# Routing in pairs of batches, earlier first norms, and preparations for the expert stage moved into the time of the last scatters

### What is the reference?

```
x = H                                             # 16 x 256 tokens of 128 numbers
x = x + attention(layernorm(x))                   # 16 heads of 8, linear: phi = elu + 1
    q, k = phi(q), phi(k); kv = k^T v; out = (q kv) / clip(q . sum(k))
    out = layernorm(out W_proj^T + b) * gamma + beta + (its input)
x = x + ffn(layernorm(x))
    logits = flat @ Wr                            # 8 experts
    top1 = the best expert; w = softmax of the two best logits
    out = w_top1 * (gelu(flat @ W1[top1]) @ W2[top1])     # 128 -> 512 -> 128
```

### Which lines change?

- GROUPS are pairs of batches up to batch 13, then two single batches; they were two triples, four pairs and two singles. So the first scatter comes at step 9 instead of 10, and every following one a step earlier. At the step of the last batch (b6 == NB - 1) GpSimd does its scatters ahead of the inverse root of that batch instead of behind it.
- The statistics of the first norm are taken by the table STATISTICS, for two batches in each of the steps 6, 7, 8 and 10; the last three batches share one norm, and all norms are done by step 10, where the last was at step 14.
- The restored residual (`restore`) and the addition of beta move one step ahead, and the constants of `more_constants` one step back.
- Between the passes ScalarE copies W1 for tiles 1 and 3 and VectorE for tiles 0 and 2 before the tiles are read, and ScalarE runs one Gelu on a single column there.
- TensorE's filler matmuls between the passes are 7, 7, 7 and 5, released by the expert table, by the scatters of the last two batches and by the last landing; they were 11, released by the table alone.
- In the first four steps of the second pass VectorE takes the new tile's statistics ahead of normalising the tile before; the tanh for the gate comes a step later, behind the copy of the transposed tile.

```diff
-    GROUPS = [(0, 3), (3, 6), (6, 8), (8, 10), (10, 12), (12, 14), (14, 15), (15, 16)]
+    GROUPS = [(b, b + 2) for b in range(0, NB - 2, 2)] + [(NB - 2, NB - 1), (NB - 1, NB)]
     PT = TB * max(hi - lo for lo, hi in GROUPS)
     GROUP_OF_LAST = {hi - 1: n for n, (lo, hi) in enumerate(GROUPS)}
     assert GROUPS[-1][1] == NB
 
-    NORMS = [(0, 1), (1, 2), (2, 3)] + [(b, min(b + 2, NB)) for b in range(3, NB, 2)]
+    NORMS = [(0, 1), (1, 2), (2, 3), (3, 5), (5, 7), (7, 9), (9, 11), (11, 13), (13, NB)]
+
+    STATISTICS = {0: (0, 1), 1: (2,), 2: (3,), 3: (4,), 4: (5,), 5: (6,), 6: (7, 8), 7: (9, 10),
+                  8: (11, 12), 9: (13,), 10: (14, 15)}
...
-        BUSY_AT_START, BUSY_BEFORE_XN, BUSY_BETWEEN = 6, 7, 11
+        BUSY_AT_START, BUSY_BEFORE_XN, BUSY_BETWEEN, BUSY_BEFORE_TILES = 6, 7, 7, 5
...
-        def norm_of(last):
-
-            return next((n for n, (lo, hi) in enumerate(NORMS) if hi - 1 == last), None)
+        def norms_after(s):
+
+            return [n for n, (lo, hi) in enumerate(NORMS) if hi - 1 in STATISTICS.get(s, ())]
...
-                b5, b6 = at(5), at(6)
+                b4, b6 = at(4), at(6)
+
+                def scatters_of_step():
+                    for n, b in SCATTERS[s]:
+                        if b == GROUPS[n][0]:
+                            pool.wait_ge(S["pos_done"], n + 1)
+                            pool.wait_ge(S["diff_done"], n + 1)
+                            pool.sem_inc(S["passed_gate"], 1)
+                        if b >= NB - 2:
+                            pool.sem_inc(S["last_rows_leave"], 1)
+                        for t in range(TB):
+                            scatter(b, t)
+                if b6 == NB - 1:
+                    scatters_of_step()
                 if b6 is not None:
...
-                if s == 4:
+                if s == 5:
                     more_constants()
-                for n, b in SCATTERS[s]:
-                    if b == GROUPS[n][0]:
-                        pool.wait_ge(S["pos_done"], n + 1)
-                        pool.wait_ge(S["diff_done"], n + 1)
+                if b6 != NB - 1:
+                    scatters_of_step()
...
+                if b4 is not None:
+                    if b4 == 0:
+                        pool.wait_ge(S["affine_in"], 32)
+                    if b4 >= 4:
+                        pool.wait_ge(S["x1_done"], b4 - 3)
                         pool.sem_inc(S["passed_gate"], 1)
-                    for t in range(TB):
-                        scatter(b, t)
-                if b5 is not None:
-                    if b5 == 0:
-                        pool.wait_ge(S["affine_in"], 32)
-                    if b5 >= 4:
-                        pool.wait_ge(S["x1_done"], b5 - 3)
-                        pool.sem_inc(S["passed_gate"], 1)
-                    pool.wait_ge(S["xx_done"], b5 + 1)
-                    g.tensor_tensor(resid[:, b5 % 4, :, :], xx[:, b5 % 2, :, :],
+                    pool.wait_ge(S["xx_done"], b4 + 1)
+                    g.tensor_tensor(resid[:, b4 % 4, :, :], xx[:, b4 % 2, :, :],
                                     beta_b[:, :].unsqueeze(1).to_broadcast([P, TB, D]), ALU.add)\
                      .then_inc(S["resid_done"], 1)
-                for n in (norm_of(0), norm_of(1)) if s == 0 else (norm_of(s + 1),):
...
+                for n in norms_after(s):
+                    lo, hi = NORMS[n]
...
             pe.wait_ge(S["table_done"], 1)
+
             keep_busy(BUSY_BETWEEN, bank[3][:, :])
+            for b in (1, 2):
+                pe.wait_ge(S["last_rows_leave"], b)
+                keep_busy(BUSY_BETWEEN, bank[3][:, :])
+            pe.wait_ge(S["scattered"], 16 * NB * TB)
+            keep_busy(BUSY_BEFORE_TILES, bank[3][:, :])
...
+            def restore(b):
+
+                act.wait_ge(S["xn_done"], b + 1)
+                act.wait_ge(S["grow1_done"], normalised_for(b) + 1)
+                if b >= 2:
+                    act.wait_ge(S["resid_done"], b - 1)
+                for t in range(TB):
+                    i = a.activation(xx[:, b % 2, t, :], xn[:, b % 4, t, :], ACT.Identity,
+                                     bias=moments1[:, b, t, 0:1], scale=grow1[:, b, t:t + 1])
+                i.then_inc(S["xx_done"], 1)
...
+                if s >= 7 and b3 is not None:
+                    restore(b3)
...
+                if s < 7 and b3 is not None:
+                    restore(b3)
...
+            load_w1(1)
+            load_w1(3)
+            act.wait_ge(S["pool_const"], 2)
+            a.activation(table_taker[:, :], ident[:, 0:1], ACT.Gelu)
...
-                if t3 in TRIPLE_OF_LAST:
-                    n = TRIPLE_OF_LAST[t3]
+                if t4 in TRIPLE_OF_LAST:
+                    n = TRIPLE_OF_LAST[t4]
...
-                if t3 is not None and t3 % 2 == 1:
+                if t3 is not None and t3 % 2 == 1 and t3 >= W1_SLOTS:
...
-                ahead = s + 1 if 1 <= s < NB - 1 else None
+                ahead = STATISTICS.get(s, ()) if s >= 1 else ()
...
-                if ahead is not None:
-                    statistics(ahead)
+                for b in ahead:
+                    statistics(b)
                 if n is not None:
                     dve.wait_ge(S["logits_done"], n + 1)
                     v.tensor_reduce(top1[:, 0:pt], logits[:, 0:pt, :], AX.X, ALU.max).then_inc(S["top1_done"], 1)
-                if s >= 3 and norm_of(s) is not None:
-                    normalise(norm_of(s))
+                for k in norms_after(s - 1) if s >= 3 else ():
+                    normalise(k)
...
             load_w1(0)
+            load_w1(2)
 
             def step(s, at):
                 t0, t2, t5, t8 = at(0), at(2), at(5), at(8)
-                if s in NORM_IN:
-                    t = NORM_IN[s]
+
+                def normalise_tile(t):
                     dve.wait_ge(S["rstd3_done"], TRIPLE_OF[t] + 1)
                     if t >= 3:
                         dve.wait_ge(S["got_in_ps"], t - 2)
                     v.tensor_scalar(got_n[:, t % 3, :], got[:, t, 0:D], moments3[:, t, 0:1], rstd3[:, t:t + 1],
                                     ALU.subtract, ALU.mult).then_inc(S["got_n_done"], 1)
+                def tile_statistics():
+                    dve.wait_ge(got_in[t0 % UT], 16 * (t0 // UT + 1))
+                    v.bn_stats(stat3[:, t0 % 2, :], got[:, t0, 0:D]).then_inc(S["stats3_done"], 1)
+
+                def tile_moments():
+                    dve.wait_ge(S["stats3_done"], t0 + 1)
+                    dve.sem_inc(S["passed_gate"], 1)
+                    v.bn_aggr(moments3[:, t0, :], stat3[:, t0 % 2, :]).then_inc(S["moments3_done"], 1)
+
+
+                first = s <= 3
+                if first:
+                    tile_statistics()
+                    tile_moments()
+                if s in NORM_IN:
+                    normalise_tile(NORM_IN[s])
                 if t8 is not None:
                     dve.wait_ge(S["gate_done"], TRIPLE_OF[t8] + 1)
                     dve.wait_ge(S["y_in_ps"], t8 + 1)
                     v.scalar_tensor_tensor(done[:, t8, :], y_ps[t8 % 2], gate[:, t8:t8 + 1], got[:, t8, 0:D],
                                            ALU.mult, ALU.add).then_inc(S["done_ready"], 1)
...
-                if t0 is not None:
-                    dve.wait_ge(got_in[t0 % UT], 16 * (t0 // UT + 1))
-                    v.bn_stats(stat3[:, t0 % 2, :], got[:, t0, 0:D]).then_inc(S["stats3_done"], 1)
+                if t0 is not None and not first:
+                    tile_statistics()
...
-                if t2 is not None and t2 % 2 == 0 and t2 >= 2:
+                if t0 is not None and not first:
+                    tile_moments()
+                if t2 is not None and t2 % 2 == 0 and t2 >= W1_SLOTS:
```

More of the change, by code:

```diff
@@ L105, in build @@
         pad_rows = sb("pad_rows", [P, ROW])
-        neg_half = sb("neg_half", [P, 2 * TB])
+        neg_half = sb("neg_half", [P, 3 * TB])
         x_sb = sb("x_sb", [P, NB, SEQ])
@@ L121, in build @@
         pos = sb("pos", [P, NB, TB], I32)
-        stat1 = sb("stat1", [P, 2, TB, 6])
+        stat1 = sb("stat1", [P, 4, TB, 6])
         xn = sb("xn", [P, 4, TB, D])
@@ L179, in build @@
         done = sb("done", [P, NT, D])
+        table_taker = sb("table_taker", [P, 1])
         bank_0, banks_kv = ps("bank_0", [P, 512]), ps("banks_kv", [P, 1024])
@@ L221, in build @@
             "n_chosen_done", "ranks_in_ps", "pos_sel_done", "seen_done", "pos_done",
-            "padding_in", "scattered", "counts_in_ps", "table_step", "table_done",
+            "padding_in", "last_rows_leave", "scattered", "counts_in_ps", "table_step", "table_done",
             "stats3_done", "moments3_done", "eps3_added", "rstd3_done", "gap_done", "tanh_done", "gate_done",
@@ L434, in step @@
                      .then_inc(S["resid_done"], 1)
-                for n in (norm_of(0), norm_of(1)) if s == 0 else (norm_of(s + 1),):
[L436 to L444, removed]
+                for n in norms_after(s):
```

(24 more changed lines are left out.)

### What did one profiled run look like?

One profiled execution on the slowest core, in us unless ns is written; L12 is line 12 of the kernel. 1 busy time (PEld: TensorE's weight loads), 2 busy tenths in 40 slices (PEclk: granted clock), 3 DMA queues, 4 the chain that ended last, 5 costly groups with the idle time before them and its releaser, 6 DMA issues.

```text
span 200.7 us, 4713 instructions
## 1 busy us (share of the span) xinstructions
PE 164.0 (82%) x1169; PEld 138.4 (69%) x1169; DVE 134.3 (67%) x619; ACT 115.8 (58%) x345; POOL 130.4 (65%) x186
## 2 busy tenths in 40 slices
PE   5868999999999999740710689999999999999910
PEld 2357777877667787520200479999999999999910
DVE  3778889989899899998301465676676576674110
ACT  4788899898887897420000175665666566566400
POOL 4563943578878877887751333767867676787640
PEclk9999999999999999998585559999999999999995
DMA  3999230000001001101111222322212220001000
GB/s 100 302 447 423 102 100 0 2 30 28 27 27 31 27 28 30 40 32 35 53 53 40 56 64 59 94 75 72 72 54 75 67 69 36 39 22 44 34 4 0
DMA packets 10137, 14.50 MB, mean 72 GB/s; under 512 B 2217, under 2 KB 8235, under 8 KB 9726
## 3 DMA queue, kind: packets, MB, share of 16 engines
q1 hardware_dynamic: 7328, 9.16, 14.1%
q0 software_dynamic: 2416, 4.77, 6.9%
q10 hardware_dynamic: 366, 0.27, 0.5%
HBM read 9.42 MB, written 5.22 MB: 73 GB/s over the span
## 4 chain that ended last, share of the span: by engine, by line
PE 44%; POOL 19%; issue 13%; DVE 11%; DMA 4%; ACT 3%; SPq 1%; POOLq 1%; ACTq 0%; DVEq 0%
PE bank L639 18%; POOL expert_rows L394 10%; PE bank L629 9%; PE banks_kv L629 9%; POOL resid L432 3%; POOL rstd L404 2%; DMA x_sb<-x 2%; POOL rstd L443 2%; PE banks_kv L546 1%; DVE stat L850 1%; DMA expert_rows<-rows,pos 1%; DVE rows L956 1%; PE banks_kv L623 1%; PE bank L623 1%; PE banks_proj L602 1%
## 5 line engine op out<-in xcount | busy, mean ns | idle before, releaser
L461 POOL DMA_INDIRECT out<-done,got x39 | 39.5, 1012 | 12.5 <-issue 9.8
L639 PE MATMUL bank<-w_sb,hid 128*128 x312 | 42.2, 280 | 0.0
L639 PEld LDWEIGHTS bank<-w_sb,hid 128*128 128x128 f32 x312 | 38.8, 196 | 0.4 <-issue 0.3
L394 POOL DMA_INDIRECT expert_rows<-rows,pos x32 | 32.1, 1002 | 9.1 <-issue 8.5
L1090 DVE SCALAR_TENSOR_TENSOR done<-bank,gate,got 128x128 f32<-128x128 f32 x39 | 13.6, 348 | 15.9 <-PE bank L639 15.7
L629 PE MATMUL banks_kv<-got_T,w_tile 128*128 128x128 f32 x160 | 22.4, 286 | 0.3 <-ACT got_T L758 0.3
L629 PE MATMUL bank<-got_T,w_tile 128*128 128x128 f32 x152 | 21.1, 284 | 0.8 <-ACT got_T L758 0.8
L629 PEld LDWEIGHTS banks_kv<-got_T,w_tile 128*128 128x128 f32 x160 | 20.6, 202 | 0.5 <-ACT got_T L758 0.5
L629 PEld LDWEIGHTS bank<-got_T,w_tile 128*128 128x128 f32 x152 | 19.3, 199 | 1.2 <-ACT got_T L758 1.2
L754 ACT ACTIVATE hid<-banks_kv 128x512 f32<-128x512 f32 x20 | 11.9, 597 | 11.8 <-PE banks_kv L629 11.8
L602 PE MATMUL banks_proj<-wpj,attnT 128*128 128x265 f32 x64 | 18.7, 386 | 0.0
(11 more groups left out here) (169 smaller groups left out, 400.8 us busy)
## 6 DMA issues: line engine op xcount, KB each, us to landing
w_sb<-w SPq DMA_DIRECT2D x2, 2048.0 KB, 15.3
got<-expert_rows SPq DMA_DIRECT2D x39, 65.0 KB, 1.9
x_sb<-x SPq DMA_DIRECT2D x1, 1024.0 KB, 8.5
out<-done,got POOLq DMA_INDIRECT x39
expert_rows<-pad_rows POOLq DMA_DIRECT2D x1, 520.0 KB, 5.7
x_sb<-x SPq DMA_DIRECT2D x1, 512.0 KB, 6.4
expert_rows<-rows,pos POOLq DMA_INDIRECT x32, 2.4
x_sb<-x SPq DMA_DIRECT2D x2, 128.0 KB, 3.6
```

The source lines that it names most:

```text
L394: g.indirect_dma_start(out=rows_dram, in_=rows[:, b, t, :], out_offset=bass.IndirectOffsetOnAxis(ap=pos[:, b, t:t + 1], axis=0), in_offset ...
L461: g.indirect_dma_start(out=out, out_offset=bass.IndirectOffsetOnAxis(ap=got[:, t9, TOKEN:TOKEN + 1].bitcast(I32), axis=0), in_=done[:, t9, ...
L639: mm = t_.matmul(y_ps[h], hid[:, h, c, :], w2_sb[:, bass.ds(expert * HID + P * c, P)], start=c == 0, stop=c == CH - 1)
```

### What were the times without the change?

| what | value |
|---|---|
| time, median of 3 | 203.26 us (202.7 to 204.04) |
| the profiled execution's own time | 202.42 us |
| its span | 200.7 us |
| PE busy, share of the span | 164.0 us, 82% |
| DVE | 134.3 us, 67% |
| POOL | 130.4 us, 65% |
| ACT | 115.8 us, 58% |

### What was predicted before the run?

GpSimd was taken to limit the first pass's end, and TensorE the second pass after its start. 203.26 us less 3.3 (first pass) and 5.5 (second pass's start) gave 194.5 us, range 191 to 198.5; faster 0.93.

### Did it help?

Faster: a run takes 3.4% less time than it did.

| | before | after |
|---|---|---|
| time, median | 203.63 us (202.7 to 204.04, 4 runs) | 196.0 us (195.72 to 197.26, 4 runs) |
| ratio | | 0.966 (95% interval 0.962 to 0.970) |
| the profiled execution's own time | 202.42 us | 195.88 us |
| its span | 200.7 us | 194.2 us |
| DVE / POOL / ACT busy | 134.3 / 130.4 / 115.8 us | 133.5 / 130.6 / 116.1 us |

A forecast was written before the change was run, and what follows sets the result against it.

The forecast's parts named there:

- GpSimd bounds the end of the first pass, and an earlier start of the scatters comes out at the end: End of first pass: with scatters a step earlier, six of ten are left after the last inverse root, saving 5.1 us.
- The two scatters ahead of the last root hold it up by 1.8 us: End of first pass: GpSimd needs some 6 us from one root to the next, against about 4.1, giving back 1.8 us.
- Two batches' statistics in a step cost 1 to 2 us, about what GpSimd gains without first norms: Middle of first pass, TensorE and VectorE nearly full: paired statistics and one more group cost 1 to 2 us, offset on GpSimd.
- The first pass saves 3.3 us: Whole first pass: earlier scatters save 5.1 us, the held-up root gives back 1.8 us, so 3.3 us are saved.
- The start of the second pass saves 5.5 us, with the third product 6.4 us behind the first tile: Start of second pass: 2.8 us from first tile to first W1 product, 6.4 to the third instead of 11.9; 5.5 saved.
- The clock being up is one of the reasons: Start of second pass: TensorE's clock, at half before (2.08 us for 8 matmuls), is up; part of the 5.5 us saved.
- The table load of 1.28 us is taken off the path: Start of second pass: the table load before the first Gelu, 1.28 us, is done beforehand; part of the 5.5 us saved.
- Statistics ahead and tanh behind the copy: Start of second pass: statistics taken ahead and tanh put behind the copy; part of the 5.5 us saved, not sized apart.
- The way to a slower kernel that the prediction named: Both passes: VectorE's extra work on the path, root held up 2.6 us, clock falls, start gains nothing: about 206 us; slower 0.03.

### Why was the prediction right, and which of its terms were off?

The main cause of the gain. The change took 203.63 us to 196.0, 7.6 us less where 8.8 us were forecast, and the gain has two causes of nearly equal size that add up by the medians. One: with routing in pairs of batches GpSimd has two scatters and an addition less to do behind the last batches, it issues the last scatter 2.8 us earlier (100.39 us against 103.19), and the tiles can be read 2.5 us sooner. With the first pass changed alone the kernel took 200.08 us. Two: the way from the first tile to the third tile's W1 product is 7.74 us in place of 11.89, since work of TensorE, VectorE and ScalarE is done before the tiles arrive, or in an order in which they wait less for one another. With that alone the kernel took 199.83 us, against 203.7 before on the same chip.

1. *GpSimd bounds the end of the first pass, and an earlier start of the scatters comes out at the end.* Right for the end, but not because of the start. From the first scatter to the last it is 61.6 us in both kernels (41.56 to 103.19 and 38.77 to 100.39), which is chance: with the first norms put back alone, the first scatter came at 37.90 us and the last at 100.33, 62.4 us behind it. GpSimd is not full in between. In the changed kernel it waited 0.4 to 0.7 us for the batch's squares ahead of each of six roots from 56.55 to 79.16 us; the batches set its pace, with TensorE busy 9.98 of every 10 us there. From the root of the last batch but one on, its own work decides: to the last scatter it took 13.20 us (87.19 to 100.39) in place of 16.73 (86.46 to 103.19). That is two scatters less (2.55 us), the addition of beta that had stood there (0.74 us), and a wait of 0.24 us. The pairs, the addition a step earlier and the scatters ahead of the last root were not run apart.

2. *The two scatters ahead of the last root hold it up by 1.8 us.* Right: the last batch's squares are done at 91.36 us and the root starts at 93.00, 1.6 us later, 5.8 us behind the root before it where 6 were forecast and 4.2 stood before.

3. *Two batches' statistics in a step cost 1 to 2 us, about what GpSimd gains without first norms.* Not quite: this was put at nothing and cost 0.7 us. The root of step 9 is 2.0 us later than before (37.83 us against 35.82), that of step 16 0.7 us (70.09 against 69.35), and that of the last batch but one still 0.7 us (87.19 against 86.46). The early norms are not the reason: with them undone and the pairs kept, that root came at 87.15 us, the last scatter at 100.33, and the kernel took 195.1 us. The first batch's root is already 0.6 us later (23.25 against 22.63); why is open. The early norms are worth nothing.

4. *The first pass saves 3.3 us.* Close: 2.8 us at the last scatter, which is the 3.5 us of point 1 less the 0.7 us of point 3, and 2.5 us at the first tile. The last scatter's issue to the first tile's statistics takes 5.52 us in place of 5.20.

5. *The start of the second pass saves 5.5 us, with the third product 6.4 us behind the first tile.* The order of work was read rightly, the size too large: 4.15 us and 7.74 us; the first product came 3.3 us behind the first tile in place of 2.8, as it stands behind the second tile's transpose. What was left out in the sum is that the third product stands behind the fourth tile's transpose in TensorE's order. That waits for a normalisation at 113.09 us, which VectorE does behind the sixth tile's statistics at 112.54, for which it had waited 1.60 us. The inverse root that the normalisation needs was done at 112.06 us, so about 1.0 us of this is the late sixth tile; without it the third product would stand near 6.7 us, an estimate from these rows (113.65 less 1.0, less 105.91).

6. *The clock being up is one of the reasons.* Not borne out by time. With the old 11 fillers the first two products ran at half clock, 1.91 us each, and the third came 0.7 us later, but the kernel took 196.16 us, and its traced execution 195.88 us, as long as that of the changed kernel. With the first norms put back alone they took 1.92 and 1.66 us, and the third product came only 0.1 us later (7.81 us). It depends on how long the clock stays down: the first W2 product, ahead of the third W1 product on TensorE, took 1.06 us there, 1.33 with the old fillers (third product at 8.46 us), and 1.91 with the early table load left out (9.08 us). Nor do the new fillers hold the clock up: of six traced executions with them, only that of the changed kernel ran both products at full clock. That the clock was up in its trace is luck.

7. *The table load of 1.28 us is taken off the path.* Not shown to be worth anything. Without the early load the kernel took 196.72 us, with executions (196.32 to 197.4 us) that overlap those of the changed kernel (195.72 to 197.26). In its trace Gelu ended 0.6 us before TensorE was free for the first W2 product (112.63 against 113.25 us); the clock was down there. With the clock up the load would fit in too, by an estimate from the changed kernel's rows: Gelu would end 1.28 us later, at 112.20 us, and the first W2 product, 1.15 us long, at 113.35, ahead of the fourth tile's transpose at 113.49. The Trainium skill ("ScalarE: Activation LUTs", "What ACT_TABLE_LOAD costs") gives about 1283 ns for the load and a drain of about 1380 ns besides; the load agrees with the trace (1.28 us), but no such drain shows here: the tanh before it ended at 110.72 us, the load ran from 110.74 to 112.02 and Gelu began at 112.03.

8. *Statistics ahead and tanh behind the copy.* In the kernel before, the second tile's copy waited from 112.79 to 115.80 us behind a tanh, which waited for VectorE, and a W1 copy; with the change that wait is gone. What each order is worth alone stays open. VectorE's old order put the third product 1.1 us later (197.03 us), ScalarE's 0.9 us; by time the latter cost 2.3 us (198.31 us, with executions from 196.41 to 198.87). But in both traces the first two products took 1.56 to 1.92 us each with the clock falling or down, so the 1.1 and 0.9 us hold a part of the clock: against the trace with the old fillers, at half clock too, they are 0.4 and 0.2 us. What is shown is the sum. With the second pass's start changed alone, and the clock at 0.50 as in the kernel before, the third product stood 9.05 us behind the first tile, 2.8 us nearer than before; the remaining 1.3 us of the 4.15 come or go with the clock, as in point 6. No one part alone is shown to carry it, and the parts hide one another.

The way to a slower kernel that the prediction named would have needed VectorE's extra work on the path to the end, and a start of the second pass that gains nothing with the clock down. The middle of the pass did become up to 2.9 us later (the root of step 11, 48.06 us against 45.13), but all except 0.7 us of it was made up before the last batches, and the start gained 2.8 us with the clock down.

### What carries over to other kernels?

When an in-order engine follows a pipeline at the pace of others and is alone on the path only behind the last items, count what it still has to do there: here twelve scatters and an addition, and ten scatters after the change. Smaller groups upstream shorten that tail; relief for the engine in the middle, where it waits anyway, was worth nothing here. At the start of a pipeline look for waits in the order of each engine's work (an operation that waits, placed ahead of one that could run) on all engines at once, since the parts hide one another. Before a trace is set against another, look at the granted clock in both: here five of six traces with the same fillers had it down, and differences of 0.6 to 1.1 us between them were in part the clock's. An engine's clock is worth what it saves only up to its next wait: half clock for two products moved the third by 0.1 to 0.7 us and made no difference in the time that was measured.

### What did the runs show of the hardware?

- The granted clock after a pause is not the same from one execution to another. Between 110 and 115 us it was 1.00 (2.4 GHz) in the traced execution of the changed kernel and 0.50 (1.2 GHz) in that without the early table load, with the same 26 fillers before. TensorE had been idle for 0.60 us before its first transpose in the one, and for 2.23 us in the other, where the clock had risen sooner (0.84 against 0.56 between 100 and 105 us) and the fillers had so ended sooner. In the three traced executions with one other part put back and the same fillers TensorE had been idle for 0.99 to 1.54 us there, and the clock fell to 0.50 during the first two products or just before.
- It can fall within a phase and reach the path there: in the kernel with only the second pass's start changed, the clock fell between 85 and 90 us, and the last batch's root came at 92.14 us in place of 90.69. In all traced executions with the changed first pass that root came at 92.97 to 93.11 us, since it stands behind four scatters in GpSimd's order.
- A load of one tile (65 KB) took 1.8 us to land in the median, but the sixth took 2.95 us in the changed kernel, and the normalisation that TensorE waited 1.07 us for stood behind it. With VectorE's new order the sixth tile's statistics began 6.5 to 6.6 us behind the first tile's in three traced executions and 5.55 to 5.6 in three others; why is not shown.
